# One-hot columns of 1029 elements, lookups of the second block in its first eight chunks, and an earlier rounding of the pairs

## The chip, the cores and the metric

The kernel runs on one core of a Trainium2 chip. The metric is the device time of one execution in microseconds. A core has TensorE (matmuls, PE in the profile, with PEld for its weight loads), VectorE (DVE), ScalarE (ACT), GpSimd (POOL) and SyncE (SP), each with its own instruction stream; they meet by semaphores. Here SP issues most DMAs and GpSimd the gathers.

## The reference

A recommendation tower. For 2048 samples it takes one row of 128 floats from each of 26 tables, by the sample's ids, and adds the bottom vector as a 27th feature. Then it takes the products of all pairs of features and runs three layers.

```python
e = jnp.stack([tbl_0[ids[:, 0]], ..., tbl_25[ids[:, 25]]], axis=1)
all_emb = jnp.concatenate([r_bottom_output[:, None, :], e], axis=1)
gram = jnp.einsum('bfd,bgd->bfg', all_emb, all_emb)
z = gram[:, _TRIU_I, _TRIU_J]                        # 351 pairs
h = jnp.concatenate([z, r_bottom_output], axis=1)
h = jnp.maximum(h @ W_top1 + b_top1, 0.0)            # 479 -> 512
h = jnp.maximum(h @ W_top2 + b_top2, 0.0)            # 512 -> 256
y = h @ W_top3                                       # 256 -> 1
```

Eleven of the tables have 1000 rows, the others 1250 to 125000.

## The kernel before

The batch is 16 tiles of 128 samples, in four blocks of four tiles.

**Two ways to fetch a row.** The 11 tables of 1000 rows are looked up by matmul. A visit (`lookup`, L562) takes one table for two blocks, 1024 samples, in 8 chunks of 125 rows. For each chunk there is a one-hot column: 125 partitions, one per row, by the samples. VectorE makes columns 0, 1, 3, 4, 6 and 7 by comparing the samples' ids with the partition's row number (`build`, L812, the comparison at L817). ScalarE makes columns 2 and 5 in two steps (`act_chunk`, L701, at L707 and L710). The columns stand in a ring of six (`WIDE_RING`); `wait_for_place` (L386) waits until TensorE has used the column six before. TensorE multiplies the table's high and low parts with each column (L577, L578), 32 matmuls for a visit; ScalarE makes the high part (L699), VectorE the low one by a subtraction (`table_low_part`, L809). ScalarE copies the two accumulators out (L725), for a later block into `staged`, which SP parks in DRAM (`park`, L461) and loads back (`looked`, L473). There are 21 visits: ten ahead of the first product, seven among block 0's products and four among block 1's (`AMONG`).

A column and the ids of a visit have the same number of elements, `WIDTH`. The ids lie on all partitions in `wanted`, as `ID_ROWS` rows of `ID_RUN` at a pitch of `ID_PITCH`: 6 rows of 171 at a pitch of 172, 1026 elements, of which the first 1024 are used. The comparison reads these rows and writes one run of 1026. SP loads the ids (`load_wanted`, L446), two to three visits ahead. ScalarE reads and writes the same shapes.

All other rows are gathered by GpSimd: 248 indirect DMAs (L549) of 128 rows each, in groups of four, ten groups in the ring (40 gathers). GpSimd waits before a group until TensorE has turned the group ten before. A turn (`turn`, L585, the transposes at L590) puts a group's features on the partitions; ScalarE copies them to `features` (L686).

**Products.** A tile's products are four chunks (`gram_chunk`, L593) of 16 pairs of small matmuls (L608), 16 chunks in a block. Chunks 1 and 3 of a tile are copied out by ScalarE, 0 and 2 by VectorE (L674); the ring of chunks is three deep (`GRAM_RING`). SP stores the copies to `square` in DRAM and loads them again as `pairs`.

**Layers.** When a block's pairs have landed, VectorE rounds them in three steps (`split_pairs`, L842: a cast at L853 and a subtraction at L855 each). For block 0's layers it first waits until the last parked tiles have left `staged`, whose room `pairs_hi` shares. Layer 1 is L613 to L615, its outputs go through ScalarE (L743), and VectorE rounds these too. A block's layers stand among the next block's products; the last block's layers are in two parts at the end.

**The order.** `products_and_others` (L125) writes one order of steps for all engines: lookups, chunks, layers. In block 1 the four lookups are spread over its first ten chunks, and block 0's layers begin before chunk 10, counted from 0 (`LAYERS_AT`). `order` (L154) adds the turns by estimated lengths. Each engine walks through the same `ORDER` and does its share. VectorE's `split_pairs(part)` comes at the step ("layer1", part, 0).

Of the kernel before, what the change touches and what calls it, by code (L numbers as in the profile page):

```python
# [11 lines left out]
BLOCK_TILES = 4  # L12
TILES = BATCH // P
BLOCKS = TILES // BLOCK_TILES
BLOCK = P * BLOCK_TILES
# [19 lines left out]

VISIT_BLOCKS = 2
ID_RUN, ID_PITCH = 171, 172
ID_ROWS = 3 * VISIT_BLOCKS  # L40
WIDTH = ID_ROWS * ID_RUN
WIDE_RING = 6

GROUP = 4
# [22 lines left out]
TILE_CHUNKS = RUN // CHUNK_GROUPS  # L67
# [40 lines left out]

VISITS = [(i, (b, b + 1)) for b in range(0, BLOCKS, VISIT_BLOCKS) for i in range(LOOKUPS[b])]
FIRST_LATER = LOOKUPS[0]  # L110
# [11 lines left out]
LAYERS_AT = (None, 10, 10, 10)  # L122

def products_and_others():  # L125

    def layers(part):
        return [[("layer1", part, m)] for m in range(M1)] + [[("layer2", part, 0)]]

    def spread(others, n):  # L130

        return [[step for other in others[i * len(others) // n:(i + 1) * len(others) // n] for step in other]
                for i in range(n)]

    steps = [("lookup", v, 0) for v in range(FIRST_LATER)]
    for b in range(BLOCKS):
        first = b * BLOCK_TILES
        steps += [("bottom", first + q, 0) for q in range(BLOCK_TILES)]
        steps += [("place", first + q, 0) for q in range(BLOCK_TILES) if first + q not in PLACED_AFTER.values()]
        chunks = [("gram", first + q, j) for q in range(BLOCK_TILES) for j in range(TILE_CHUNKS)]  # L140
        others = [[("lookup", FIRST_LATER + v, 0)] for v in range(sum(AMONG[:b]), sum(AMONG[:b + 1]))]
        before = spread(others, LAYERS_AT[b] if b else len(chunks))
        before += layers(b - 1) + [[("output", b - 1, 0)]] if b else []
        for i, chunk in enumerate(chunks):
            steps += before[i] if i < len(before) else []
            steps.append(chunk)
            if chunk in PLACED_AFTER:
                steps.append(("place", PLACED_AFTER[chunk], 0))
    for part in range(BLOCKS - 1, len(PARTS)):
        steps += [step for place in layers(part) for step in place] + [("output", part, 0)]  # L150
    return steps
# [89 lines left out]
def dlrm_tower(nc, xT, ids, onehot_ids, row_numbers, gathered, onehot_tables, w1, b1, w2, b2, w3, square,  # L241
               parked, out):
    with ExitStack() as ctx:
# [106 lines left out]
        def landings(ring, n):  # L350
            return 16 * (n // ring + 1)
# [453 lines left out]
        def _(dve):  # L805
# [36 lines left out]
            def split_pairs(part):  # L842
                if part == 0:
                    for k in range(len(PARKED) - STAGED_RING, len(PARKED)):
                        dve.wait_ge(staged_landed[k % STAGED_RING], landings(STAGED_RING, k))
                else:
                    dve.wait_ge(accumulated, FILL["output", last_on_tiles_of(part), 0] + 1)
                dve.wait_ge(pairs_landed[part % 2], 16 * sum(LOADS_OF_SP[part % 2:part + 1:2]))
                if part == len(PARTS) - 1:
                    dve.wait_ge(last_pairs_landed, 16 * (len(TRIPLES) - SP_LOADS))  # L850
                for k in range(PAIR_TILES):
                    raw, hi, lo = (tiles(part, of)[:, :, :, k, :] for of in (pairs, pairs_hi, pairs_lo))
                    dve.tensor_copy(hi, raw).then_inc(pairs_high, 1)  # L853
                    dve.wait_ge(pairs_high, part * PAIR_TILES + k + 1)
                    dve.tensor_tensor(lo, raw, hi, ALU.subtract).then_inc(pairs_split, 1)  # L855
# [13 lines left out]
            for kind, x, y in ORDER:  # L869
                if kind == "lookup":  # L870
                    build(x, (6, 7))
                    if x + 1 < len(VISITS):
                        build(x + 1, (0, 1))
                        table_low_part(x + 1)
                        build(x + 1, (3, 4))
                    if x == LOOKUPS[0] - 3:
                        split_bottom(0)
                elif kind == "bottom":
                    fill_slot0(x)
                elif kind == "gram":  # L880
                    if y in DVE_CHUNKS:
                        products_out(x, y)
                    if (x, y) == (BLOCK_TILES, TILE_CHUNKS - 1):
                        dve.wait_ge(weights_high, 2)
                        dve.tensor_tensor(w1_lo[:], w1_raw[:], w1_hi[:], ALU.subtract).then_inc(weights_split, 1)
                        dve.tensor_tensor(w2_lo[:], w2_raw[:], w2_hi[:], ALU.subtract).then_inc(weights_split, 1)
                elif kind == "layer1":
                    if y == 0:
                        split_pairs(x)
                    split_h1(x, y)  # L890
                elif kind == "layer2":
                    dve.wait_ge(accumulated, FILL["layer2", x, M2 - 1] + 1)
                    if x < BLOCKS - 1:
                        split_bottom(x + 1)
# [60 lines left out]
```

## Time and profile before

| | us |
|---|---|
| median of three runs | 501.54 |
| lowest, highest | 501.17, 502.87 |
| profiled execution | 501.93 |
| its span | 500.1 |

The mean granted TensorE clock of the profiled execution is 0.867 of full speed. The span is cut into 40 slices of 12.5 us in the page's second part:

```profile
PE   1999967058523979979765897969867898689997
PEld 1878845047411867857543675757646776566787
DVE  4677632156000634434421650623211431133243
ACT  5688942149700655636881651523261135423232
POOL 5888777745775166766543456464553357310010
PEclk9999997559755897999875887979996899799999
```

Each digit is the busy share of a slice in tenths, and in the row PEclk the granted clock in tenths of full speed (2.4 GHz; the lower level is 1.2 GHz). The first five slices or so are the ten lookups ahead of block 0's products, with gathers beside them. The last slices hold products and layers of the last blocks, with few gathers.

A line of a timeline reads: start, duration, engine, line, operation, written and read tiles with shapes, and in brackets how long the engine had stood idle before it and what ended that. "remote" is a release for which the profile names no work of this core. "issue" is time in which nothing that the profile shows was waited for.

### The profile page before, as it was taken

Reading aid. Unit: us, or ns where it says so; the run is one execution under the profiler, and the core shown is the slowest. Engines: PE = TensorE matmul, PEld = TensorE weight load, DVE = VectorE, ACT = ScalarE, POOL = GpSimd, SP = SyncE. Lnnn points to the kernel's source line nnn. Section 1 sums busy time; section 2 is a strip of 40 time slices with the busy share of each in tenths; the row PEclk is TensorE's granted clock in tenths of the full one; section 3 lists DMA queues with packets and bytes.
Section 4 is the critical chain, followed back from the end, with each engine's and each line's share of the span. In section 5 each row is a group of like instructions: output and inputs, shape, how many; then the busy total and the mean of one; then the engine's idle time right before and its main releaser. Section 6 shows DMA issues by size and latency. Waiting matters only on the chain.

```text
span 500.1 us, 8273 instructions
## 1 busy us (share of the span) xinstructions
PE 386.2 (77%) x3348; PEld 301.2 (60%) x3348; DVE 180.5 (36%) x276; ACT 231.4 (46%) x297; POOL 261.9 (52%) x258
## 2 busy tenths in 40 slices
PE   1999967058523979979765897969867898689997
PEld 1878845047411867857543675757646776566787
DVE  4677632156000634434421650623211431133243
ACT  5688942149700655636881651523261135423232
POOL 5888777745775166766543456464553357310010
PEclk9999997559755897999875887979996899799999
DMA  8767744143611497556561443264233632321120
GB/s 222 219 185 233 218 126 152 47 135 107 220 52 42 137 308 215 173 168 189 160 205 38 144 125 91 92 216 163 72 96 83 245 119 70 87 67 29 33 61 1
DMA packets 45703, 66.83 MB, mean 134 GB/s; under 512 B 15874, under 2 KB 32132, under 8 KB 45154
## 3 DMA queue, kind: packets, MB, share of 16 engines
q1 hardware_dynamic: 37438, 49.43, 32.1%
q0 software_dynamic: 8064, 16.35, 11.4%
q8 instruction: 27, 0.44, 0.4%
q10 hardware_dynamic: 164, 0.52, 0.3%
q14 instruction: 10, 0.08, 0.1%
HBM read 52.34 MB, written 13.93 MB: 133 GB/s over the span
## 4 chain that ended last, share of the span: by engine, by line
PE 59%; issue 15%; another core or an unknown queue 14%; ACT 7%; DVE 3%; DMA 1%; SPq 0%; DVEq 0%; ACTq 0%
PE gram L608 15%; PE acc L577 14%; PE acc L578 13%; PE turned L590 5%; PE acc L613 4%; PE acc L614 4%; PE acc L615 4%; ACT features L686 2%; DVE onehot L817 2%; ACT h L707 2%; PE acc L652 2%; DMA row_number<-in_row_numbers 1%; ACT onehot L710 1%; ACT staged L750 1%
## 5 line engine op out<-in xcount | busy, mean ns | idle before, releaser
L549 POOL DMA_INDIRECT rows<-in_tbl,index x248 | 258.7, 1043 | 179.2 <-PE turned L590 94.7
L577 PE MATMUL acc<-onehot,table_hi 125*128 125x512 f32 x336 | 148.0, 440 | 43.8 <-issue 16.4
L608 PE MATMUL gram<-features 128*54 128x52 f32 x2048 | 89.1, 232 | 51.8 <-issue 48.9
L817 DVE TENSOR_SCALAR onehot<-wanted,row_number 125x1026 fp32r<-125x1026 int32 x126 | 94.3, 767 | 92.6 <-PE acc L578 47.3
L578 PE MATMUL acc<-onehot,table_lo 125*128 125x512 f32 x288 | 123.4, 429 | 3.2 <-issue 3.0
L608 PEld LDWEIGHTS gram<-features 128*54 128x54 f32 x2048 | 74.4, 144 | 70.9 <-issue 68.1
L577 PEld LDWEIGHTS acc<-onehot,table_hi 125*128 125x128 f32 x336 | 70.6, 210 | 68.0 <-issue 32.2
L707 ACT ACTIVATE h<-wanted,row_number 125x1026 f32<-125x1026 int32 x42 | 48.7, 1160 | 72.3 <-remote 35.1
L578 PEld LDWEIGHTS acc<-onehot,table_lo 125*128 125x128 f32 x288 | 60.4, 210 | 18.3 <-issue 5.0
L674 DVE COPY products<-gram 117x416 f32<-117x416 f32 x32 | 18.9, 591 | 140.9 <-remote 109.4
L674 ACT COPY products<-gram 117x416 f32<-117x416 f32 x32 | 16.1, 503 | 89.1 <-remote 60.5
L710 ACT ACTIVATE onehot<-h,row_number 125x1026 fp32r<-125x1026 f32 x42 | 48.5, 1155 | 1.4
L686 ACT COPY features<-turned 128x512 f32<-128x512 f32 x64 | 38.7, 619 | 22.4 <-remote 18.5
L590 PE MATMUL turned<-identity,rows 128*128 128x128 f32 x248 | 41.4, 296 | 6.0 <-ACT features L686 4.5
L590 PEld LDWEIGHTS turned<-identity,rows 128*128 128x128 f32 x248 | 30.0, 149 | 14.5 <-issue 9.8
L743 ACT ACTIVATE h<-acc,b_sb 128x512 f32<-128x512 f32 (+1 forms) x20 | 12.0, 602 | 42.4 <-PE acc L615 39.3
L613 PE MATMUL acc<-pairs_hi,w_hi 128*128 128x512 f32 (+1 forms) x60 | 22.3, 372 | 4.3 <-DVE pairs_lo L855 3.8
L433 POOL DMA_DIRECT2D pairs<-square x4 | 2.4, 622 | 42.6 <-PE acc L615 42.6
L809 DVE TENSOR_TENSOR table_lo<-table_raw,table_hi 125x1024 fp32r<-125x1024 f32 x18 | 21.9, 1218 | 6.0 <-DMA row_number<-in_row_numbers 6.0
L736 ACT COPY features<-looked 128x1280 f32<-128x1280 f32 (+1 forms) x16 | 22.4, 1429 | 0.0
L615 PE MATMUL acc<-pairs_hi,w_lo 128*128 128x512 f32 (+1 forms) x60 | 21.7, 362 | 0.1
L614 PE MATMUL acc<-pairs_lo,w_hi 128*128 128x512 f32 (+1 forms) x60 | 21.7, 361 | 0.0
(45 smaller groups left out, 282.6 us busy)
## 6 DMA issues: line engine op xcount, KB each, us to landing
wanted<-in_onehot_ids SPq DMA_DIRECT2D x21, 513.0 KB
parked<-staged SPq DMA_DIRECT2D x32, 256.0 KB
table_raw<-in_tbl SPq DMA_DIRECT2D x17, 448.0 KB
looked<-parked SPq DMA_DIRECT2D x2, 2816.0 KB
square<-products SPq DMA_DIRECT2D x64, 84.5 KB
rows<-in_tbl,index POOLq DMA_INDIRECT x248
looked<-parked SPq DMA_DIRECT2D x1, 2560.0 KB
pairs<-in_tbl SPq DMA_DIRECT2D x3, 448.0 KB
```

The source lines that it names most:

```text
L549: pool.indirect_dma_start(out=rows[:, n % ROWS_RING, i, :], out_offset=None, in_=gathered[f], in_offset=bass.IndirectOffsetOnAxis(ap=index ...
L577: pe.matmul(to, table_hi[0:ROW_PARTS, v % HIGH_RING, c, :], of, start=(c == 0), stop=False)
L578: last = pe.matmul(to, raw_table(v, low=True)[0:ROW_PARTS, c, :], of, start=False, stop=(c == CHUNKS - 1))
L590: last = pe.transpose(turned[:, n % 2, i, :], rows[:, n % ROWS_RING, i, :], identity[:])
L608: last = pe.matmul(gram[row:row + HELD * SLOTS, n % GRAM_RING, i * WIDE:(i + 1) * WIDE], of.rearrange("d s f -> d (s f)"), of[:, :, 1:SLOT ...
L613: pe.matmul(to, w_hi, x_hi, start=first, stop=False)
L614: pe.matmul(to, w_hi, x_lo, start=False, stop=False)
L615: return pe.matmul(to, w_lo, x_hi, start=False, stop=last)
L686: nc.scalar.copy(features[:, t % FEATURE_RING, :, 1 + GROUP * g:1 + GROUP * g + size, :].rearrange("d u f e -> d f u e"), turned[:, n % 2, ...
L707: nc.scalar.activation(near, ids_of(v, slice(0, ROW_PARTS)), ACT.Abs, bias=row_number[0:ROW_PARTS, CHUNKS + 1 + c:CHUNKS + 2 + c]).then_in ...
L710: nc.scalar.activation(onehot[0:ROW_PARTS, columns_of(v, c)], near, ACT.Relu, scale=-1.0, bias=row_number[0:ROW_PARTS, CHUNKS:CHUNKS + 1]) ...
L817: dve.tensor_scalar(onehot[0:ROW_PARTS, columns_of(v, c)], ids_of(v, slice(0, ROW_PARTS)), row_number[0:ROW_PARTS, c:c + 1], None, ALU.is_ ...
```

## The change

Three things change.

`ID_RUN`, `ID_PITCH` and `ID_ROWS` become 147, 148 and 7: the ids of a visit are 7 rows of 147 elements, 1029 in all, an odd number, and so is each one-hot column. The 1024 that are used stay the same; the array of ids in DRAM is padded by 5 rather than by 2 elements. The comparisons, ScalarE's two steps and the load of the ids all go over 1029 elements.

`LOOKUPS_AMONG` says over how many chunks a block's lookups are spread: 16 in block 0, as before, and 8 in block 1, where it was 10. Block 1's four lookups then stand before its chunks 1, 3, 5 and 7; they stood before 2, 4, 7 and 9. The layers keep their place. Some turns fall between other steps; from the second step of block 0's layers on the order is the same. With steps as G for a chunk (tile.chunk), L for a lookup (visit) and A for block 0's first step of layer 1, without turns:

```
before  G4.0 G4.1 L17 G4.2 G4.3 L18 G5.0 G5.1 G5.2 L19 G5.3 G6.0 L20 G6.1 A G6.2
after   G4.0 L17 G4.1 G4.2 L18 G4.3 G5.0 L19 G5.1 G5.2 L20 G5.3 G6.0 G6.1 A G6.2
```

`ROUNDED_BEFORE` moves VectorE's `split_pairs` for the layers of blocks 0, 1 and 2: it now comes just before VectorE's copy of chunk 8 of the following block (tile 6, 10 or 14, chunk 0), not at the layer's first step, before chunk 10. The last block's two parts keep it at their layer's first step.

```diff
-ID_RUN, ID_PITCH = 171, 172
-ID_ROWS = 3 * VISIT_BLOCKS
+ID_RUN, ID_PITCH = 147, 148
+ID_ROWS = 7
 WIDTH = ID_ROWS * ID_RUN
+assert WIDTH % 2 and WIDTH >= VISIT_BLOCKS * BLOCK
...
+LOOKUPS_AMONG = (16, 8, 8, 8)
+ROUNDED_BEFORE = 8
...
-        before = spread(others, LAYERS_AT[b] if b else len(chunks))
-        before += layers(b - 1) + [[("output", b - 1, 0)]] if b else []
+        before = spread(others, LOOKUPS_AMONG[b])
+        if b:
+            before += [[] for _ in range(LAYERS_AT[b] - LOOKUPS_AMONG[b])] + layers(b - 1) + [[("output", b - 1, 0)]]
...
                 elif kind == "gram":
+                    b, q = divmod(x, BLOCK_TILES)
+                    if b and q * TILE_CHUNKS + y == ROUNDED_BEFORE:
+                        split_pairs(b - 1)
                     if y in DVE_CHUNKS:
                         products_out(x, y)
...
                 elif kind == "layer1":
-                    if y == 0:
+                    if y == 0 and x >= BLOCKS - 1:
                         split_pairs(x)
                     split_h1(x, y)
```

## Rows read from the trace of the kernel before

**Rows 1.** The page: span, busy share of each engine, chain that ended last.
```profile
span 500.1 us, 8273 instructions
PE 386.2 (77%) x3348; PEld 301.2 (60%) x3348; DVE 180.5 (36%) x276; ACT 231.4 (46%) x297; POOL 261.9 (52%) x258
PE 59%; issue 15%; another core or an unknown queue 14%; ACT 7%; DVE 3%; DMA 1%; SPq 0%; DVEq 0%; ACTq 0%
```

**Rows 2.** Busy us and instructions by stretch: PE, PEld, DVE, ACT, POOL, clock, DMA.
```profile
20.50:60.20 39.70, 39.70 (x184) 32.06 (x182) 28.68 (x35) 34.94 (x41) 31.77 (x27) 1.00 0.73 214
73.80:105.00 31.20, 11.97 (x36) 8.54 (x36) 5.91 (x8) 7.13 (x9) 20.95 (x22) 0.61 0.30 88
131.00:154.00 23.00, 5.94 (x64) 4.46 (x64) 0.59 (x1) 4.32 (x5) 17.51 (x19) 0.57 0.24 68
```

**Rows 3.** Timelines, lookup 7: its start on PE, then DVE, ACT and POOL.
```profile
73.84 0.79 PE L577 MATMUL acc<-onehot,table_hi 125*128 125x512 f32 x1 [3.68 <-issue]
...
102.30 0.75 DVE L817 TENSOR_SCALAR onehot<-wanted,row_number 125x1026 fp32r<-125x1026 int32 x1 [10.16 <-remote]
...
104.40 0.59 ACT L725 COPY looked<-acc 128x512 f32<-128x512 f32 x1 [6.11 <-remote]
...
99.63 0.95 POOL L549 DMA_INDIRECT rows<-in_tbl,index  x1 [0.30 <-issue]
104.73 1.20 POOL L549 DMA_INDIRECT rows<-in_tbl,index  x1 [4.16 <-remote]
```

**Rows 4.** Timelines, block 0's first chunks: copies out, GpSimd's first and last gather (of 28).
```profile
151.48 0.59 DVE L674 COPY products<-gram 117x416 f32<-117x416 f32 x1 [28.31 <-remote]
...
162.92 0.51 ACT L674 COPY products<-gram 117x416 f32<-117x416 f32 x1 [27.60 <-remote]
...
123.47 0.94 POOL L549 DMA_INDIRECT rows<-in_tbl,index  x1 [1.59 <-PE turned L590]
...
157.25 0.95 POOL L549 DMA_INDIRECT rows<-in_tbl,index  x1 [0.31 <-issue]
```

**Rows 5.** Waits of GpSimd: us in total, times, longest.
```profile
POOL rows L549 <- PE turned L590: 94.7, 20, 14.6
```

**Rows 6.** The page's groups: busy us, mean ns of one, idle before.
```profile
L817 DVE TENSOR_SCALAR onehot<-wanted,row_number 125x1026 fp32r<-125x1026 int32 x126 | 94.3, 767 | 92.6 <-PE acc L578 47.3
...
L707 ACT ACTIVATE h<-wanted,row_number 125x1026 f32<-125x1026 int32 x42 | 48.7, 1160 | 72.3 <-remote 35.1
...
L809 DVE TENSOR_TENSOR table_lo<-table_raw,table_hi 125x1024 fp32r<-125x1024 f32 x18 | 21.9, 1218 | 6.0 <-DMA row_number<-in_row_numbers 6.0
```

**Rows 7.** Timeline of VectorE within one lookup.
```profile
37.79 1.61 DVE L817 TENSOR_SCALAR onehot<-wanted,row_number 125x1026 fp32r<-125x1026 int32 x2 [1.63 <-PE acc L578]
```

**Rows 8.** Timeline of GpSimd within the same lookup.
```profile
33.80 1.62 POOL L549 DMA_INDIRECT rows<-in_tbl,index  x1 [0.30 <-issue]
...
37.28 0.95 POOL L549 DMA_INDIRECT rows<-in_tbl,index  x1 [0.30 <-issue]
...
39.86 1.52 POOL L549 DMA_INDIRECT rows<-in_tbl,index  x1 [0.30 <-issue]
```

**Rows 9.** Gathers (L549) by stretch: busy us and count, clock, DMA.
```profile
4.00:105.00 101.00, 76.11 (x69) 0.88 0.59 169
105.00:165.00 60.00, 36.10 (x36) 0.67 0.37 114
165.00:215.00 50.00, 28.66 (x26) 0.93 0.71 224
```

**Rows 10.** Timelines at block 0's layers: VectorE, then TensorE.
```profile
332.80 0.43 DVE L853 CAST pairs_hi<-pairs 128x512 fp32r<-128x512 f32 x1 [9.29 <-DMA parked<-staged]
...
334.01 0.80 PE L613 MATMUL acc<-pairs_hi,w_hi 128*128 128x512 f32 x1 [3.80 <-DVE pairs_lo L855]
...
338.15 1.56 PE L608 MATMUL gram<-features 128*54 128x52 f32 x32
```

**Rows 11.** Timeline of TensorE's weight loads at block 2's layers: third wait.
```profile
450.58 0.19 PEld L613 LDWEIGHTS acc<-pairs_hi,w_hi 128*128 128x128 f32 x1 [0.53 <-DVE pairs_lo L855]
```

## The prediction

> **What bounds the kernel.** I read the page's engine shares and the chain of work that ended last first. TensorE is busy 77% of the span, but only 59% of the chain is TensorE work; 15% is "issue" and 14% is put down to "another core or an unknown queue", on a kernel with one core [rows 1]. So nearly a third of the chain is time in which the records name no waited-for work. Next I read, by stretches, where TensorE is idle. From 20.5 to 60.2 us it is busy 39.70 of 39.70 us, at full clock, although GpSimd issues gathers all the while. From 73.8 to 105 it is busy 11.97 of 31.20, and from 131 to 154 5.94 of 23.00, with the granted clock at 0.61 and 0.57 [rows 2]. Those stretches are the time to be had or lost.
>
> What is late there? Lookup 7 begins at 73.84 and ends near 104.4, where its neighbours take 7.9 us each. The timelines show ScalarE and VectorE standing before work that only TensorE's completion signals release: VectorE waits 10.16 us up to 102.30 and ScalarE 6.11 us up to 104.40, both "remote", while GpSimd's gathers run gap-free, 0.95 us and 0.30 us of issue each, up to 100.58 [rows 3]. The same picture at tile 4's first chunk: VectorE waits 28.31 us, up to 151.48, and ScalarE 27.60 us, up to 162.92, for chunks whose matmuls had been recorded far earlier; GpSimd ran 28 gathers on end, from 123.47 to 158.20 [rows 4]. I read this as: TensorE's signals arrive late while GpSimd gathers unobstructed. GpSimd itself is not late: it waits 94.7 us in 20 pieces for TensorE to have turned its rows [rows 5], so its ring of 40 gathers is full most of the time and TensorE never waits for rows.
>
> **The one-hot columns, 1026 to 1029.** VectorE's comparison for one column takes 767 ns in the mean, ×126; its subtraction of a table's low part, 1024 elements, takes 1218 [rows 6]. 1026 elements in 767 ns is faster than one element per step at the subtraction's rate; the comparison runs at nearly two. The old source is 6 rows of 171 against a destination of 1026 elements; the new one is 7 rows against 1029, an uneven split. I take it that the double rate goes. That is a reason, not a row; the nearest row at the slow rate is the subtraction's. ScalarE's two columns per visit grow by 3 of 1026 elements: 1160 ns [rows 6] becomes 1163, nothing. The load of the ids is 7 rows of 588 bytes rather than 6 of 684; it is issued two visits ahead, behind the same waits, and costs nothing.
>
> The Trainium skill ("Vector Engine (DVE) Microarchitecture Reference", 5.1 Performance modes) says that a one-source 4-byte operation in SBUF uses both read ports if the outermost dimension is even, or odd and equal on both sides. By it 6 against 1026 has the fast mode and 7 against 1029 hasn't; the 767 ns agree for the old shape, and no row here shows the new one.
>
> What does this do to VectorE? In the steady lookups a period is 7.9 us, with six columns and one subtraction: 6 × 0.767 + 1.22 = 5.8 us, and the timeline shows it idle 1.63 us before a pair of columns [rows 7]. With the slow columns it is 6 × 1.224 + 1.22 = 8.6 us: VectorE passes TensorE's 7.9 and becomes the bound, +0.7 us for each of some six lookups in a row ahead of the first chunk that run at full pace now, and +0.5 us at the very first column, on which TensorE waits: +4.5 in all. The later lookups stand between chunks, where VectorE is idle by tens of us; I give them +0.5. Sum +5; bounds 0 (rate kept) and +9 (0.7 in all 12 full-pace lookups, and the first column).
>
> And to the gathers? A gather that stands alone takes 0.95 us; beside the columns it takes 1.62 and 1.52, and the one at 37.28 between them 0.95 [rows 8]. Over the stretch from 4 to 105 us, 69 gathers take 76.11 us, 10.6 above 69 × 0.95; from 105 to 165, 36 take 36.10, 1.9 above; from 165 to 215, 26 take 28.66, 4.0 above [rows 9]. If the slow comparison leaves GpSimd alone, all this goes. What that is worth hangs on the stalls: lookup 7 stands until GpSimd's run ends. If the run ends 10.6 us earlier, so does the stall, at best −10.6; at worst 0, as the run begins when TensorE frees the ring's places, which is no earlier. The subtractions may stretch gathers too, and remain. Between 0 and −10.6 I take −6. For the shorter runs behind chunk 0, 5.9 us of stretch by the same halving, −3.
>
> The Trainium skill ("SBUF — State Buffer", SBUF: two separate sides) says that VectorE in a two-port mode holds the port pair that it shares with GpSimd, which then can't write its descriptors. The stretch beside the columns agrees; the sum would be the same by it.
>
> **Block 1's lookups, one or two chunks earlier.** Four lookups stand before chunks 1, 3, 5 and 7 of block 1 (counted from 0) rather than 2, 4, 7 and 9; the layers of block 0 still begin before chunk 10. Their matmuls, columns, copies and the parking DMAs are the same; what moves is that two more chunks and two turns follow the last lookup. Now VectorE waits 9.29 us for that lookup's parked tile, up to 332.80, and TensorE 3.80 us, up to 334.01, for the pairs that VectorE rounds then [rows 10]. The two chunks and turns now fill TensorE's wait: a chunk at the half clock of that stretch takes 1.56 us [rows 10]. The wait shrinks by about that of one, with VectorE's rounding still 3.2 us behind the landing: −2, at best −3.8, at worst +1 (a lookup before chunk 1 wants its ring of columns, and the accumulators' copies on ScalarE, earlier). ScalarE and SP issue in the same order behind it: SP's park, then its load of the looked-up tile, each earlier too.
>
> **Pairs rounded ahead of the ninth chunk's copy.** Three casts and three subtractions, 3.2 us of VectorE, now in front of its copy of chunk 8 rather than behind it, at the layer's first step. The new wait stands on VectorE, with chunk 8's copy queued behind it; TensorE needs that copy three chunks on. In block 1 the wait is for the parked tile, which in the new order is about due then; it can cost a wait of some 3 us, which I leave to rival C. In block 2 TensorE has no wait for the rounding now, so nothing goes. In block 3 it waits three times, 0.46, 0.53 and 0.53 us, up to 450.58 [rows 11]: −1.5, bounds 0 and −1.5.
>
> **Sum.** 501.93 is the profiled execution's own time, 0.39 above the median 501.54. +5 −6 −3 −2 −1.5 = −7.5: 494.4 in its terms, 494.0 at the median. The forecast's own range: best −10.6 −5.9 −3.8 −1.5 with +5, 484.7; worst +9 −6 −2 −1.5 −1, near 500. So 484 to 500.
>
> **Rivals.** A, slower: TensorE's signals are late whenever GpSimd is unobstructed, and it is VectorE's fast columns which, by stopping GpSimd 40% of the time, let them through. Then the first lookups stall as lookup 7 does now. For it: TensorE keeps pace from 20.5 to 60.2 exactly where the columns obstruct the gathers, and both long stalls have VectorE all but idle (5.91 of 31.20 us busy, one copy in 23 us) [rows 2]. Against: at 37.79 VectorE was released by a signal within an unstretched gather [rows 7, 8]. Price: lookup 7 took 30.6 us, 22.7 over its 7.9. If all lookups go so until the ring of 40 gathers is full, 40 × 1.25 = 50 us, then 50 × (1 − 7.9/30.6) = 37 us are lost, 539; if half of it, 520. Some of it comes back, as later runs have fewer gathers left. It decides from the point where lookups 1 to 5 take over 10 us each; the band is 505 to 540, its middle 520.
>
> B, the columns keep their double rate (the change doesn't do what it says for VectorE): only the two orders count, −3.5, 498.0.
>
> C, the signals' stalls depend on neither; VectorE becomes the bound and nothing is given back: +9 at the top, +5 −3.5 at the bottom, with a wait of 3 us on VectorE for the parked tile: 503 to 512, 505 in the middle.
>
> **Chances.** Forecast 0.43, A 0.32, B 0.12, C 0.13. 0.3% is 1.5 us, about what a measurement can tell from no change. Faster (below 500.0): the forecast but its last 0.02, and B without 0.02, 0.51; within: those and 0.04 of C, 0.08; slower: 0.32 + 0.09 = 0.41. The range from 482 to 530 leaves out the upper part of A (0.12) and little below. The forecast's own is 484 to 500.
>
> **What would show it.** VectorE's columns at 1.22 us; gathers of 0.95 beside them; lookups 1 to 6 at 8.6 us each (A: over 10, TensorE's records broken by "issue" or waits for columns); lookup 7's stall ending 5 to 11 us earlier; no wait above 2 us for `pairs_lo` near 330; the three waits near 450 gone. The prediction is wrong if TensorE's share before 60 us falls well below 90%, or if the stall of lookup 7 ends when it does now though GpSimd's run ends earlier.

## The result

| | before | changed |
|---|---|---|
| median of 10 runs, us | 502.89 | 521.47 |
| lowest, highest | 497.6, 508.76 | 509.78, 530.49 |
| profiled execution's span | 500.1 | 513.7 |

The change makes the kernel slower: the ratio is 1.021, interval 1.0125 to 1.0293. Runs of the changed kernel scatter by 4%, and the ratio compares only the undisturbed ones of each, which is why it is less than that of the medians.

The gathers on the page of the kernel before, then the gathers and VectorE's columns on that of the changed kernel (the columns before are in [rows 6]):

```profile
L549 POOL DMA_INDIRECT rows<-in_tbl,index x248 | 258.7, 1043 | 179.2 <-PE turned L590 94.7
...
L559 POOL DMA_INDIRECT rows<-in_tbl,index x248 | 243.2, 981 | 209.2 <-PE turned L600 121.4
...
L827 DVE TENSOR_SCALAR onehot<-wanted,row_number 125x1029 fp32r<-125x1029 int32 x126 | 154.7, 1279 | 70.2 <-remote 41.0
```

A column takes 1279 ns rather than 767, and a gather 981 rather than 1043: both near the forecast. What was not forecast as the likeliest stands in the stretches (PE, PEld, DVE, ACT, POOL, clock, DMA), the first two as in [rows 2]:

```profile
20.50:60.20 39.70, 10.49 (x41) 7.09 (x38) 7.90 (x7) 6.85 (x8) 30.01 (x32) 0.65 0.30 84
73.80:105.00 31.20, 31.20 (x143) 25.26 (x142) 30.84 (x27) 27.63 (x32) 14.06 (x15) 1.00 0.66 195
```

The stretch in which TensorE had been busy all the time is now its longest stall, and the one that had held the stall of lookup 7 is now full. The timelines of VectorE, ScalarE, TensorE and GpSimd in that stall:

```profile
26.65 1.28 DVE L827 TENSOR_SCALAR onehot<-wanted,row_number 125x1029 fp32r<-125x1029 int32 x1 [4.52 <-PE acc L588]
30.14 1.28 DVE L827 TENSOR_SCALAR onehot<-wanted,row_number 125x1029 fp32r<-125x1029 int32 x1 [2.20 <-PE acc L588]
35.86 1.29 DVE L827 TENSOR_SCALAR onehot<-wanted,row_number 125x1029 fp32r<-125x1029 int32 x1 [4.44 <-issue]
44.22 1.28 DVE L827 TENSOR_SCALAR onehot<-wanted,row_number 125x1029 fp32r<-125x1029 int32 x1 [7.07 <-remote]
...
64.59 1.28 DVE L827 TENSOR_SCALAR onehot<-wanted,row_number 125x1029 fp32r<-125x1029 int32 x1 [17.95 <-remote]
...
55.48 1.15 ACT L717 ACTIVATE h<-wanted,row_number 125x1029 f32<-125x1029 int32 x1 [29.59 <-remote]
...
22.19 0.39 PE L588 MATMUL acc<-onehot,table_lo 125*128 125x512 f32 x1
...
31.48 0.50 PE L587 MATMUL acc<-onehot,table_hi 125*128 125x512 f32 x1 [2.29 <-DVE onehot L827]
...
60.26 0.95 POOL L559 DMA_INDIRECT rows<-in_tbl,index  x1 [0.31 <-issue]
67.01 0.95 POOL L559 DMA_INDIRECT rows<-in_tbl,index  x1 [5.80 <-remote]
```

VectorE makes one column at a time, each released later than the last. The column at 30.14 takes the ring place of the second column of lookup 1 (counted from 0), whose last matmul is that of 22.19 and ended at 22.6: the release is 7.6 us late, that at 44.22 is 19.8 us late, and that at 64.59, the latest, 38.3 us. The other way round nothing is late: TensorE starts at 31.48, 0.06 us after VectorE's column of 30.14 ends. GpSimd gathers without a gap from 4.4 to 61.2 us, 44 gathers. Within 7.4 us of its stop, at 68.64, the columns start on time again. The trace models the ends of matmuls. So it can't tell a late signal from a matmul that really ended late; "late signal" below stands for either.

I use two figures for all runs below. "Ends" are the ends of a lookup's 32nd matmul in TensorE's timeline. The "delay" is the start of a column on VectorE, where VectorE had been idle before it, less the end of the last matmul that read the column six before. The table shows ends in us:

| lookup | before | changed |
|---|---|---|
| second | 28.2 | 32.9 |
| third | 36.3 | 77.3 |
| eighth | 84.5 | 117.4 |
| ninth | 114.9 | 125.7 |
| tenth | 122.8 | 135.0 |
| last chunk of tile 15 | 476.9 | 490.4 |

The eighth and ninth (7 and 8, counted from 0) are what the prediction calls lookup 7's stall. There it read the lines wrongly: 73.84 is a matmul within lookup 7, and by the ends the stall before spans both lookups, 47.0 us for the two where two others take 15.8. After the third lookup the changed kernel needs 7.9 to 9.3 us for each; so it is spared the stall before, 31 us, but has one of its own, 44.4 us for the third lookup. 12.3 us are left at the tenth lookup, 13.5 at the last chunk.

### The profile page after: what moved, and what is told of

It is laid out like the page before. It is cut to its first block, busy times and chain, and to the rows that moved or that the text cites. A ratio compares the mean times of both kernels' runs of the same rounds, so it can differ in the third digit from the quotient of the medians.

```text
span 513.7 us, 8273 instructions
## 1 busy us (share of the span) xinstructions
PE 384.1 (75%) x3348; PEld 298.6 (58%) x3348; DVE 239.2 (47%) x276; ACT 232.4 (45%) x297; POOL 246.3 (48%) x258
## 4 chain that ended last, share of the span: by engine, by line
PE 59%; issue 16%; another core or an unknown queue 11%; ACT 7%; DVE 4%; DMA 1%; SPq 0%; ACTq 0%; DVEq 0%
PE gram L618 15%; PE acc L587 13%; PE acc L588 13%; PE turned L600 5%; PE acc L623 4%; PE acc L625 4%; PE acc L624 4%; DVE onehot L827 3%; ACT h L717 2%; ACT features L696 2%; PE acc L662 1%; DMA row_number<-in_row_numbers 1%; DVE table_lo L819 1%; ACT features L746 1%
## 5 line engine op out<-in xcount | busy, mean ns | idle before, releaser
L559 POOL DMA_INDIRECT rows<-in_tbl,index x248 | 243.2, 981 | 209.2 <-PE turned L600 121.4
L587 PE MATMUL acc<-onehot,table_hi 125*128 125x512 f32 x336 | 146.1, 435 | 58.5 <-ACT looked L735 19.4
L827 DVE TENSOR_SCALAR onehot<-wanted,row_number 125x1029 fp32r<-125x1029 int32 x126 | 154.7, 1279 | 70.2 <-remote 41.0
L618 PE MATMUL gram<-features 128*54 128x52 f32 x2048 | 87.2, 230 | 52.1 <-issue 50.6
L588 PE MATMUL acc<-onehot,table_lo 125*128 125x512 f32 x288 | 121.7, 422 | 3.9 <-issue 3.5
L618 PEld LDWEIGHTS gram<-features 128*54 128x54 f32 x2048 | 72.9, 142 | 69.1 <-issue 67.2
L717 ACT ACTIVATE h<-wanted,row_number 125x1029 f32<-125x1029 int32 x42 | 48.8, 1163 | 81.2 <-remote 39.5
L720 ACT ACTIVATE onehot<-h,row_number 125x1029 fp32r<-125x1029 f32 x42 | 48.6, 1157 | 1.4
L870 DVE CAST onehot<-h 128x512 fp32r<-128x512 f32 (+1 forms) x20 | 7.5, 375 | 45.9 <-ACT h L753 37.3
L735 ACT COPY staged<-acc 128x512 f32<-128x512 f32 x32 | 17.8, 587 | 12.5 <-PE acc L588 12.5
L746 ACT COPY features<-looked 128x1280 f32<-128x1280 f32 (+1 forms) x16 | 22.6, 1447 | 0.0
## 6 DMA issues: line engine op xcount, KB each, us to landing
square<-products SPq DMA_DIRECT2D x64, 84.5 KB
```

Source lines behind the costliest of these rows:

```text
L559: pool.indirect_dma_start(out=rows[:, n % ROWS_RING, i, :], out_offset=None, in_=gathered[f], in_offset=bass.IndirectOffsetOnAxis(ap=index ...
L587: pe.matmul(to, table_hi[0:ROW_PARTS, v % HIGH_RING, c, :], of, start=(c == 0), stop=False)
L588: last = pe.matmul(to, raw_table(v, low=True)[0:ROW_PARTS, c, :], of, start=False, stop=(c == CHUNKS - 1))
L618: last = pe.matmul(gram[row:row + HELD * SLOTS, n % GRAM_RING, i * WIDE:(i + 1) * WIDE], of.rearrange("d s f -> d (s f)"), of[:, :, 1:SLOT ...
L717: nc.scalar.activation(near, ids_of(v, slice(0, ROW_PARTS)), ACT.Abs, bias=row_number[0:ROW_PARTS, CHUNKS + 1 + c:CHUNKS + 2 + c]).then_in ...
L720: nc.scalar.activation(onehot[0:ROW_PARTS, columns_of(v, c)], near, ACT.Relu, scale=-1.0, bias=row_number[0:ROW_PARTS, CHUNKS:CHUNKS + 1]) ...
```

## The experiments

Theory S: TensorE's completion signals come late while GpSimd gathers in an unbroken run, and the fast columns had held that back. Theory V: VectorE's slower columns cost by themselves. Theory O: the orders cost.

### The parts of the change

`e1_width_only`: the kernel before with

```diff
-ID_RUN, ID_PITCH = 171, 172
-ID_ROWS = 3 * VISIT_BLOCKS
+ID_RUN, ID_PITCH = 147, 148
+ID_ROWS = 7
```

> The kernel before, with the columns and ids at 7 rows of 147 alone; both orders as before. Theory S (TensorE's signals come late while GpSimd's gathers run unbroken, and VectorE's fast columns had broken that run): the first lookups stall, the third ends past 60 us where it ended at 36.3 before, and lookup 7's stall near 75 to 104 us is gone; the time is 1.02 to 1.05 of before. Theory V (VectorE's slower columns cost by themselves, as the bound of each lookup): the third lookup ends by 40 us, every lookup takes about 8.6 us, and the time is 1.01 to 1.02 of before. Theory O (the two orders did it): 1.00.

Measured: median 520.57 us beside 503.66 (1.034 as medians); its four runs are 512.34 and three from 520.30 to 521.15. The third lookup ends at 78.0, the tenth at 135.8. The width alone brings the stall.

`e2_order_only`: the changed kernel with those lines turned back.

> The changed kernel with the columns and ids at 6 rows of 171 again: only the two orders are changed. By the sum of the prediction: 0.993 of before (-3.5 us, bounds -5 and +1). Theories S and V: the first ten lookups run as in the kernel before, the tenth ends near 123 us, lookup 7 stalls. Theory O: 1.02 or more.

Measured: 0.9946, interval 0.9896 to 0.9996, so −2.7 us for the two orders, of −3.5 forecast. That is a small step: the medians of all runs are level, 503.59 and 503.66. Third lookup 34.4, tenth 117.5. VectorE's wait of [rows 10] goes from 9.29 us to this, and TensorE's 3.80 us for the pairs is gone altogether:

```profile
320.47 0.43 DVE L863 CAST pairs_hi<-pairs 128x512 fp32r<-128x512 f32 x1 [5.20 <-DMA parked<-staged]
```

### What decides the columns' rate

`e3_view`: the changed kernel with

```diff
+                        column = onehot[0:ROW_PARTS, columns_of(v, c)].rearrange("p (r n) -> p r n", n=ID_RUN)
-                        dve.tensor_scalar(onehot[0:ROW_PARTS, columns_of(v, c)], ids_of(v, slice(0, ROW_PARTS)),
+                        dve.tensor_scalar(column, ids_of(v, slice(0, ROW_PARTS)),
```

> The changed kernel, width 1029 in all, but VectorE's comparison writes its column as 7 rows of 147, as it reads the ids, so that both sides have the same outermost count. If the rate hangs on that match, a column takes 0.77 us again, and by theory S and V alike the time is that of the run with 6 rows of 171 and the new orders, about 0.99 to 1.00 of before, the third lookup ending near 36 us. If the rate hangs on the odd width itself, or the view of one contiguous run makes no difference, a column takes 1.28 us and the time is that of the changed kernel.

Measured: 1278 ns a column, 1.043 (1.0339 to 1.0522), third lookup 78.4. The view made no difference because it never reached the engine: the trace has the same 8273 instructions with the same operands as that of the changed kernel, and the comparison writes one run of 1029 elements in both. So this run doesn't test the match of the rows. It repeats the changed kernel, and shows how far a ratio can be trusted: 1.043 here and 1.021 there, with intervals that don't overlap, for one program. Both are slower than before, but a difference of 2% between two kernels that stall says nothing.

`e6_width_1036`: seven rows of 148 at a pitch of 150.

```diff
+ID_RUN, ID_PITCH = 148, 150
+ID_ROWS = 7
```

> The changed kernel with 7 rows of 148 at a pitch of 150: width 1036, even in all, still an odd count of rows on the reading side. If VectorE's rate hangs on the row count, a column takes 1.28 us and all is as in the changed kernel, about 1.04 of before, the third lookup ending past 70 us. If it hangs on the total's being even, a column takes 0.77 us, the third lookup ends near 36 us and the time is about 1.00 of before (theory S: whatever the columns' rate, the stall follows it).

Measured: 1285 ns, third lookup 71.5, 1.032 (1.0185 to 1.0458). An even total does not bring the rate back.

### Away with the long run of gathers

`e4_paced_after`: the changed kernel; `AFTER[n]` is a place in TensorE's order, worked out from rough lengths of its steps, planned so that groups start 6 us apart and each at least 8 us before its turn.

```diff
                     at_least(pool, transposed, n - ROWS_RING + 1)
+                    if AFTER[n]:
+                        pool.wait_ge({"onehot_used": onehot_used, "grammed": grammed}[AFTER[n][0]], AFTER[n][1])
```

> The changed kernel, slow columns and all, with GpSimd made to wait before most groups of four gathers until TensorE has come to a given place of its work (counted in used columns and finished chunks), so that a group starts about every 6 us and about 8 us before its turn, or earlier. Same gathers, same rows. Theory S: the first stall (33 to 67 us in the changed kernel) and the one behind the first chunk go, the tenth lookup ends at 95 to 105 us instead of 135, and the time is 0.94 to 0.98 of before. Theory V: the stall is VectorE's own and stays, or the lookups take 8.6 us each; no gain from pacing: 1.02 of before or more, as GpSimd now delivers rows late.

Measured: 0.9364, interval 0.9276 to 0.9452. Third lookup 46.3, tenth 105.9; a first run of 20 gathers (4.6 to 31.3 us) is left, and a short stall with it. The run of 28 behind the first chunk is gone (12 at most, 101.1 to 116.4): tile 0's chunks end at 137.1 rather than 184.6. With slow columns and all, this kernel beats both. The same stretches of this kernel:

```profile
20.50:60.20 39.70, 31.28 (x126) 24.43 (x127) 29.18 (x25) 25.55 (x30) 25.48 (x27) 0.87 0.57 168
60.00:105.00 45.00, 43.19 (x191) 34.16 (x190) 44.90 (x40) 36.83 (x42) 31.61 (x31) 1.00 0.62 181
```

`e5_paced_order`: the same with fast columns (6 rows of 171).

> The paced gathers of the run before, with the columns at 6 rows of 171 and VectorE's fast rate (0.77 us). Theory S: pacing already keeps GpSimd's runs short, so the fast columns add little; what they save is VectorE's own 0.5 us per column, and what they cost is longer gathers. The tenth lookup ends at 90 to 98 us (105.9 with slow columns and pacing), the time is 0.92 to 0.94 of before. If fast columns and pacing hurt each other (gathers stretched to 1.6 us, rows late), the time is above that of the paced kernel with slow columns, 0.95 of before or more.

Measured: 0.945 (0.9328 to 0.9572); the interval overlaps that of the slow columns. Third lookup 35.8, tenth 107.6, a miss: TensorE keeps up, so pacing never stops GpSimd, which runs 56 gathers on end (4.2 to 85.8), and lookups 7 and 8 stall as in the kernel before, if less (ends 67.4, 83.7, 99.7).

`e7_pause`: the changed kernel with a pause of GpSimd tied to nothing; PAUSES is 8.

```diff
+                    if n:
+                        for k in range(PAUSES):
+                            pool.memset(idle[:], 0.0).then_inc(paused, 1)
+                            pool.wait_ge(paused, (n - 1) * PAUSES + k + 1)
```

> The changed kernel, slow columns, with eight small memsets on GpSimd before each group of four gathers: a pause from gathering of about 2 us, tied to nothing on TensorE. Theory S in its narrow form (only a run of gathers holds TensorE's signals back, and any pause from them lets the signals through): the third lookup ends by 45 us rather than 77, the time is 0.95 to 0.99 of before. If it is GpSimd's being busy at all, or if only a pause that waits for TensorE helps: the stall stays, the third lookup ends past 70 us, and the time is 1.04 of before or more.

The third lookup ends at 35.6, the tenth at 94.6; up to 91 us no column waits in an idle VectorE, each starts at most 3.6 us after its place is free, and VectorE is now the bound, busy throughout:

```profile
20.50:60.20 39.70, 39.24 (x174) 31.12 (x173) 39.70 (x35) 33.41 (x39) 30.86 (x67) 1.00 0.69 202
```

GpSimd's timeline shows the memsets between two groups; being at work on them for 2 us holds nothing back:

```profile
8.19 1.43 POOL L566 DMA_INDIRECT rows<-in_tbl,index  x1 [0.30 <-issue]
9.61 2.07 POOL L562 MEMSET idle<- 128x128 f32 x8
11.94 0.95 POOL L566 DMA_INDIRECT rows<-in_tbl,index  x1 [0.27 <-POOL idle L562]
```

The time is 1.0057 (1.0016 to 1.0098), above the expected 0.95 to 0.99: 40 us gained by the tenth lookup, then lost, as 7 us a group is too slow. Tile 13's chunks end at 409.1, 48 us ahead of the changed kernel's 457.1; tile 15's at 472.0, only 18 ahead.

`e8_ring5`: no wait added, less room.

```diff
-ROWS_RING = 10
+ROWS_RING = 5
```

> The changed kernel with room for 5 groups of gathered rows rather than 10. No wait is added, but GpSimd's first run is 20 to 24 gathers rather than 44 and ends near 33 us rather than 61.2, and the run behind the first chunk is 20 at most. Theory S: the third lookup ends about 28 us earlier, near 50, the tenth near 107, and the stall behind the first chunk ends 8 to 10 us earlier; the time is 0.95 to 1.00 of before, less what TensorE may have to wait for rows then. Theory V: the stall is not tied to GpSimd's run and stays where it was.

The first run is 24 gathers, to 35.1 us; the third lookup ends at 51.0 and the tenth at 108.8, both as forecast from the run's length. The time is 1.044 (1.0276 to 1.0612), not as forecast. The run behind the first chunk was still 28, since the turns free the ring while it lasts. The lead goes late in the kernel, and not by missing rows, for which TensorE waits only 5.7 us in all: from 426 to 470 us ScalarE stands for 27.8 us in two waits of the "remote" kind, with runs of 11 gathers beside it. The kernel is 25 us ahead of the changed kernel at tile 0, 20 at tile 9 and 1 at tile 15.

### The columns' price without the stall

`e9_both_fast` and `e10_both_slow`: pacing as in e5 and e4, and four memsets (about 1 us) before groups 1 to 15.

> Fast columns (6 rows of 171), the new orders, the paced gathers, and four small memsets on GpSimd (about 1 us) before each of the groups 1 to 15: the first run of 56 gathers that the paced kernel with fast columns still had (4 to 86 us, lookups 7 and 8 at 16 us each) is cut into groups of four. Theory S: all ten first lookups take 7.9 us, the tenth ends near 92 rather than 107.6 us; the time is 0.92 to 0.94 of before (about 10 us below the paced kernel with fast columns, or less if TensorE then waits for rows ahead of the first chunk). If the stall of lookups 7 and 8 is no matter of the run, it stays and the time is that of the paced one.

> The same with slow columns (7 rows of 147). With the signals' delay out of the way in both, the two together price the columns alone. Theory S: lookups take 8.3 us as in the paused kernel, the tenth ends near 96, the time is 3 to 6 us above that of the fast columns. Theory V (the columns' rate is what costs 18 us in the changed kernel): 15 us or more above.

Ends of the tenth lookup: 91.3 with fast columns, 95.0 with slow ones, both as forecast, and no stall in either. So the slow columns cost 3.7 us over ten lookups (4.2 from the first one's end). The whole times don't show it, a miss: the fast kernel's runs are 479.65, 480.92, 490.36 and 490.55 us, the slow one's 474.14 to 479.71 (0.9626, 0.9539 to 0.9712). In the profiled executions tile 15's last chunk ends level, at 455.4 and 454.8. The fast one lost its lead behind the tenth lookup: its first chunk was copied only at

```profile
135.84 0.59 DVE L723 COPY products<-gram 117x416 f32<-117x416 f32 x1 [44.12 <-remote]
```

with a run of 16 unpaused gathers from 113.4 to 133.1; in the slow one it lay at 102.0 to 121.7.

`e15_both_fast28`: pauses up to group 27 instead.

> The kernel with fast columns, paced gathers and pauses of about 1 us, the pauses now before groups 1 to 27 rather than 1 to 15. Theory S: the run of 16 gathers from 113 to 133 us is cut, VectorE's copy of the first chunk comes by 122 us rather than at 135.8, lookup 10 ends 10 to 20 us before 146, and the time is 0.93 to 0.95 of before. If that stall is something else, it stays and the time is 0.96 to 0.98.

Measured: 0.9556 (0.9468 to 0.9644), just above the range expected. The copy comes at 128.51, half of the gain that was expected; lookup 10 ends at 136.5, 9.9 us earlier. TensorE still waits for rows ahead of the chunk (its timeline), as it did in e9, 33.3 us in all where it was 23.1:

```profile
116.57 1.11 PE L639 MATMUL turned<-identity,rows 128*128 128x128 f32 x4 [5.07 <-DMA rows<-in_tbl,index]
122.85 1.11 PE L639 MATMUL turned<-identity,rows 128*128 128x128 f32 x4 [5.17 <-DMA rows<-in_tbl,index]
```

`e11_before_pause`: the kernel before with eight memsets before each group.

> The kernel before with eight small memsets on GpSimd before each group of gathers. Theory S: the stall of lookup 7 (73.8 to 104 us) goes and the tenth lookup ends near 91 rather than 122.8; the long wait behind the first chunk shrinks, too. As GpSimd then needs 7 us a group it is late for the last tiles, as with slow columns: 0.97 to 1.00 of before. If the pause helped the changed kernel only: no less than 1.00, with lookup 7 still at 30 us.

The stall of lookup 7 is gone, the tenth ends at 93.5 (91 expected). The time is 1.0729 (1.0616 to 1.0842), a clear miss: pauses and stretched gathers together make GpSimd the bound, and TensorE waits 118.1 us for rows.

```profile
PE turned L597 <- DMA rows<-in_tbl,index: 118.1, 31, 9.9
```

### Is it the columns' rate?

`e12_pause2`: e7 with two memsets a group rather than eight.

> The changed kernel with two small memsets (0.5 us) before each group rather than eight. A dose: if any gap lets the signals through, the third lookup ends by 45 us and the time is 0.95 to 0.98 of before, GpSimd being less late than with eight. If the gap must have some length, the third lookup ends between 45 and 77 us.

Neither side: the third lookup ends at 36.4, but the delay passes 4 us at 54 us and 13 at 82 us, and lookups 5 and 6 take 17 and 28 us. 0.9934 (0.9881 to 0.9987).

`e13_split_fast` (changed kernel, at = 6) and `e14_split_slow` (kernel before, at = 3):

```diff
-                        dve.tensor_scalar(onehot[0:ROW_PARTS, columns_of(v, c)], ids_of(v, slice(0, ROW_PARTS)),
+                        dve.tensor_scalar(column[:, 0:at * ID_RUN], ids[:, 0:at],
+                                          row_number[0:ROW_PARTS, c:c + 1], None, ALU.is_equal).then_inc(part_made, 1)
+                        dve.tensor_scalar(column[:, at * ID_RUN:], ids[:, at:],
```

> The changed kernel, width 1029, with VectorE's comparison in two instructions: 6 rows of 147 (882 elements) and 1 row of 147. If the rate hangs on the number of rows on both sides being even or alike, both run fast and a column takes 0.85 to 0.95 us rather than 1.28. Theory S with the rate as the cause: the third lookup ends near 36 us, the time is 0.99 to 1.01 of before. If width or the ids' layout is the cause: the third lookup still ends past 70 us and the time is 1.03 of before or more.

> The kernel before, width 1026, orders as before, with VectorE's comparison in two instructions of 3 rows of 171 (513 elements, odd) each. If the count of rows decides the rate, both run slow and a column takes 1.25 to 1.35 us. Theory S with the rate as the cause: the third lookup ends past 60 us and the time is 1.03 of before or more, as with width 1029. If the width is the cause: the third lookup ends near 36 us and the time is 1.00 to 1.01 of before.

The rate goes by the rows (a pair of three-row parts makes a column of 1.49 us, above the 1.25 to 1.35 expected, and e13's column of 0.98 us is just above its range): six rows, 882 elements, take 683 ns, three rows, 513 elements, 744:

```profile
L830 DVE TENSOR_SCALAR onehot<-wanted,row_number 125x882 fp32r<-125x882 int32 x126 | 86.1, 683 | 90.1 <-PE acc L589 50.2
```

```profile
L820 DVE TENSOR_SCALAR onehot<-wanted,row_number 125x513 fp32r<-125x513 int32 x126 | 93.8, 744 | 62.3 <-remote 31.8
```

The Trainium skill ("Vector Engine (DVE) Microarchitecture Reference", 5.1 Performance modes) has it that an even outermost count gives the two-port mode; all five shapes run agree (6 rows of 171 or 147 fast; 7 of 147, 7 of 148 and 3 of 171 slow). The one-row part of e13 has 147 elements on both sides:

```profile
L832 DVE TENSOR_SCALAR onehot<-wanted,row_number 125x147 fp32r<-125x147 int32 x126 | 37.8, 300 | 0.0
```

The slow shapes cost (1279 − 744) / 516 = 1.037 ns an element, so a slow part would take 744 − 366 × 1.037 = 364 ns by an estimate; at half that price an element the 683 ns come down to 302. So an odd count that is the same on both sides ran fast here.

e14 stalls as expected: third lookup 79.9, 1.048 (1.0381 to 1.058), width 1026 or not. But e13 stalls, too: a column takes 0.98 us, gathers are stretched (1033 ns in the mean, 1043 in the kernel before), and yet the delay is 5.9 us at 32.2 us and 20.6 at 59.0; the lookups end at 27.2, 46.7, 83.2. This is the profiled run, 516.73 us; e13's only other run took 502.87, beside 503.26 for the kernel before, and has no trace. So theory S with the rate as the cause falls in that form: in the profiled run a fast rate and stretched gathers weren't enough to keep the stall away.

### What sets the start of the delay?

In the kernels with fast columns and no pause (before, e2, e5) the delay is mostly 0.04 or 0.11 us up to 51 us, then passes 3 us at 65.5 to 67.5 us; in the changed kernel it is 7.6 at 30 us. Counting GpSimd's gathers by 60 us: before 38, e2 and e5 37 each, changed 43, e13 42, e12 39; those without a stall: e7 32, e9 31, e10 35. That gave theory P (the pace of gathers decides) and theory G (gaps decide). Against a mere count speaks the beginning: by 25 us the kernel before has begun 15 gathers, the changed one 16 and e13 15, and at 24.4 us e13's delay is 1.9 us where that of the kernel before is 0.1.

`e16_each2`: two memsets before every gather; `e17_per8`: four memsets before every second group.

> The changed kernel, slow columns, with two small memsets (0.5 us) on GpSimd before every gather: evenly spaced gathers, about 0.57 per us, and never 1 us without GpSimd at work on a gather but for these 0.8 us. Theory P (pace: TensorE's signals fall behind once more than about 0.58 gathers per us have been issued for a while, whatever their spacing): no delay over 3 us before 85 us, the tenth lookup ends by 100 us. Theory G (a gap of 1 us lets the signals through): the third lookup ends past 60 us.

> The changed kernel, slow columns, with four small memsets (1 us) before every second group: runs of eight gathers with a gap of over 1 us, about 0.72 gathers per us. Theory P: 4 gathers over 0.58 per us are reached at about 30 us; the delay passes 4 us between 28 and 40 us and a lookup stalls before 60 us. Theory G: each gap lets the signals through, the first ten lookups end by 100 us.

e16: no column starts more than 3.6 us after its place is free up to 91 us, tenth lookup at 94.9, 0.9706 (0.9678 to 0.9734). A gap of 1 us isn't needed at a slow pace; G falls in that form. e17: no stall in the ten lookups either (tenth at 96.0, no column over 3.6 us), though 38 gathers are out by 60 us, as in the kernel before; P's threshold falls. 0.9868 (0.9781 to 0.9954); its stall comes behind the first chunk, where a column waits 18.61 us:

```profile
135.28 1.28 DVE L836 TENSOR_SCALAR onehot<-wanted,row_number 125x1029 fp32r<-125x1029 int32 x1 [18.61 <-remote]
```

e12 and e17 have the same share of pauses, and only the one with the shorter gaps stalls in the ten lookups; pauses count, and the rule for their length and spacing stays open. So does what the columns have to do with the onset, and why the gathers hold TensorE's signals back at all. The sheer amount of DMA traffic isn't it: from 20.5 to 60.2 us the kernel before moves 214 GB/s [rows 2] with hardly a delay, the changed one 84 GB/s in its stall. GpSimd's issuing and the gathers' own transfers were not tested apart.

## Why the prediction was wrong

It gave 494.0 us and faster a chance of 0.51; the kernel is slower by 2.1%. Rival A, with 0.32, foresaw the early stall; its reason, that the fast columns' stopping of GpSimd lets the signals through, is not shown, as e13 stalls in spite of it. It also wanted lookups 1 to 5 above 10 us each, and only two are (12.6 and 44.4).

- **The columns.** 1224 ns were taken, 1279 measured: the rate fell as forecast. The lookups of a steady stretch take 8.3 us where 8.6 were worked out; the price over ten lookups is 3.7 us (e9, e10), 4.5 were in the sum. Right.
- **The gathers' stretch.** 16.5 us were to go (10.6, 1.9 and 4.0 in the three stretches); all but 0.2 went: the 124 gathers that now lie there take 118.0 us, and 124 × 0.95 is 117.8. Right. The stretches that answer [rows 9]:

```profile
4.00:105.00 101.00, 61.57 (x63) 0.80 0.52 146
105.00:165.00 60.00, 35.41 (x38) 0.83 0.48 146
165.00:215.00 50.00, 21.02 (x23) 0.83 0.55 179
```

- **What the shorter gathers are worth, −6.** This step failed. It took the stall's end as tied to the run's end, rightly (e8), and its beginning as given. The stall's beginning was not given: with slow columns the delay is 5.0 us at 26.7 us, where before it passed 3 us at 67, and the third lookup waits for the end of a run that starts at 4.4 us. In place of −6 stand about +8.6 us at the tenth lookup, the 12.3 less the columns' 3.7. The evidence was on the table, in the stretch that keeps full pace "although GpSimd issues gathers all the while", and was read as no danger. The release at 37.79 within an unstretched gather, which I held against rival A, was no evidence: a delay takes a run of gathers to build up (0.04 us at 40 us and 10 at 90 in the kernel before).
- **−3 behind the first chunk.** Failed. The run of 28 there takes 34.8 us (135.7 to 170.6), 34.7 before: there were no columns beside it to stretch it. From the tenth to the eleventh lookup's end it is 47.8 us, 47.4 before. The 4.0 us of stretch behind that went too, and bought nothing: from the eleventh lookup's end to the last chunk it is 307.6 us, 306.7 before.
- **The orders, −3.5.** Right in kind: the 3.80 us wait of [rows 10] and the three near 450 are gone. The size is −2.7, interval −5.2 to −0.2 (e2), and not well fixed, as the medians are level.
- **Rival A's price.** 37 us, or 18 for half of it, against 12.3 at the tenth lookup. Its loss in the first run was about right: the third lookup ends 41 us late. It said that some comes back but put no number to it: the stall of lookup 7 then has no run of gathers to meet, since the ring is full by 61 us, and the fourth to tenth lookups take 57.8 us, 86.5 before, and give back 29. (Its 30.6 us for lookup 7 rest on the misread line; with 47.0 us for two lookups in place of 15.8 the same sum gives 33.)
- **Rivals B and C.** B is out by 1279 ns. C had no gain from the gathers and TensorE held by VectorE; its time would have been 505. VectorE is the bound of the later lookups, but that costs 4 us, not 18.
- **The forecast's own range.** Its far end of 500 kept −6 for the shorter gathers and −2 for the lookups' order, where the bounds given above it are 0 and +1; by those bounds it would have been 501.5 + 9 + 1 = 511.5.
- The stated range, 482 to 530, held 521.47 by luck: it was that wide because of rival A, not because of the mechanism forecast.

## What to carry to other kernels

When a change takes away one engine's obstruction, look at what else moves with it: here the slow columns freed the gathers as planned, and with them the stall came 40 us earlier (a delay of over 3 us by 27 us, not 67). A stall whose beginning the model doesn't explain can't be priced by its end; look where the same conditions hold without a stall. Spread a long prefetch by its consumer's progress rather than let it run to the ring's end: the changed kernel with e4's one wait per group takes 6.4% less than the kernel before, but a fixed pause costs as much as it gives once the prefetching engine is late.

## What the runs showed of the hardware

While GpSimd issued indirect DMAs in a run, TensorE's semaphore increments reached VectorE up to 38.3 us after the matmul's recorded end (changed kernel, column at 64.59 us), and ScalarE stood idle for 29.59 us beside it; VectorE's increment reached TensorE within 0.1 us (the matmul at 31.48). Memsets of 2 us between groups (e7) did no such thing. In a first run without a long enough pause the delay passes 1 us after 13 to 41 gathers (e3, the kernel before), grows while the run lasts, and is gone 7.4 us after its end (0.11 us at 68.64). It differs from the stretching of a gather by a fast column (0.95 to 1.6 us), which the Trainium skill ("SBUF — State Buffer", SBUF: two separate sides) explains by a shared port that a two-port operation locks; the fall from 1043 to 981 ns agrees with that.
